# A macaron transformer layer on one core: moved work around TensorE's pauses, and the first three score units of batch 0 inside the first feed-forward stage

## The chip, the cores and the metric

The kernel runs on one core of one Trainium2 chip. The metric is the device time of one execution in microseconds (us), from runs of the same program; lower is better. In the profile PE is TensorE's matmuls, PEld its weight loads, DVE is VectorE, ACT ScalarE, POOL GpSimd and SP SyncE, which here only issues DMAs.

## What is computed

x has the shape (4, 512, 256): four batches of 512 tokens with 256 channels. Three blocks follow one another, each on a layer norm of x and each added to x:

```python
x = x + 0.5 * ffn(layernorm(x))        # stage 0
x = x + attention(layernorm(x))
x = x + 0.5 * ffn(layernorm(x))        # stage 2, the same weights

# ffn, hidden width 704: W = (wq - 128) * scale per row
down(silu(gate(x)) * up(x))
# attention, 16 heads of 16 channels, 4 key/value heads, causal, rotary positions
q, k = rope(x @ Wq), rope(x @ Wk);  v = x @ Wv
softmax(q k^T / 4 + causal) v @ Wproj
```

## The kernel before

**Precision.** Everything is float32. For the large products each operand is split into a high part (a copy rounded for TensorE, made by ScalarE) and a low part (the difference, made by VectorE for x and by GpSimd for the hidden values), and `split3` (L434) sums two or three products of parts (L436, L438, L440). q and k are split in three bfloat16 parts, which stand under one another in 96 rows, so that a score is one matmul of 96 rows.

**Stage 0.** A chunk is one batch. `chunk(stage, c, ...)` on TensorE (L542) goes over six hidden tiles i: `gate_up` (gate and up, 8 products of 512 columns), then `down` of tile i-2 into two banks, the last two down tiles of a chunk behind the first gate_up of the next. A position in a chunk is written (c, i). For each hidden tile ScalarE does `silu` (L1185), VectorE `hidden` (the product, `hf`, L885), ScalarE `high_h` (`hh`, L1195), GpSimd `low_h` (`hl`, L1416); `down` waits for the last. After a chunk VectorE scales the down banks (`add_down`, delta, L869), GpSimd adds them to X (`add_rows`, L1437). The layer norm of the next chunk runs beside: VectorE `row_stats` (L793, L800) and `row_sums` (L806, L809), GpSimd `deviation` (mean and rstd, L1368 to L1371), VectorE `normalize` (L820), TensorE `transpose_x` (L473), ScalarE `high_x` (L1109), VectorE `low_x` (L826).

In chunks 1 to 3, attention's part of batch 0 (whose stage 0 result is ready after chunk 0) is mixed in at fixed positions: its norm and transposes (number `FIRST`, buffer xa which is ytok, bank tr_bank), three projections (`project_qkv`, tile 0 is k and v, tiles 1 and 2 are q), their copy `q_raw` (L1115), an exchange of halves by DMA (`swap`, `q_swap`), the rotary products (`rope` on GpSimd L1398, L1400, L1403; `first_q` on VectorE for tile 1, L893 to L904), and the splitting into bfloat16: `high_q` (ScalarE L1129), `rest_q` (GpSimd L1407), `middle_q` (ScalarE L1133), `low_q` (GpSimd L1411). GpSimd also makes the low parts of the projection weights there (`split_projections`, L1385, L1389).

**SyncE** (L381 to L417) carries out its list in order, each entry with its wait: `swap`, `write` (the three parts to a DRAM tensor `expand`, after low_q), `read_k` and `read_q(b, g)` (from there into kst and qst, in the score layout, after the write has landed), `max_rows(b, g)` (the row maxima, three DMAs of 4 KB, after `copy_max`). `q_in[g]`, `k_in` and `m_rows` are their semaphores.

**Attention.** `STEPS` is four slots (key/value groups) of 11 units. Each engine goes over all steps of batch b; in a step TensorE does one score unit of group (b, slot) (L636, and L641 adds the causal mask; units 0 to 2 are the first query tiles), one unit of `shifted` (L665, the scores again, transposed and with the maximum taken off) of the group two slots before, parts of `values` (L680) three slots before and of `outputs` (L691) four slots before. VectorE takes `row_max` (L996) and at a slot's end `split_max`; at (slot + 1, 5) TensorE transposes the maxima (`maxima`, L653) and ScalarE copies them (`copy_max`, mT, L1251). ScalarE's exponentials are L1259, GpSimd's masks L1467. Scores use a ring of four banks together with jobs of the neighbouring batches, at fixed steps (slot, i): transposes of x for batch b+2's or b+1's chunk (`X_AT`; L592), the projections of batch b+1 (`PROJECT_AT`), v (`V_AT`), and of batch b-1 y and the output projection. The rotary products and the splitting of batch b+1 are at `ROPE_AT`, `HIGH_AT`, `REST_AT`, `MIDDLE_AT`, `LOW_AT`. At (3, 9) GpSimd does the `deviation` and all four tiles of `normalize` (L1379) of the next x, which TensorE transposes at (0, 3) and (0, 5) of the next batch. Slots 0 and 1 of batch 0 have no exponentials, since these run two slots behind.

**The end of the last chunk of stage 0.** TensorE does gate(3,5), down 2 and down 3, the transposes of v, then

```python
                if following is None:
                    down(n, HT - 2, low)
```

and `down(.., HT - 1, ..)` (L580); attention starts behind a wait for all of `h_done` (L753). GpSimd's `rest_q(0, 2)` and `low_q(0, 2)` stand at the start of attention, behind the row additions of chunk 3; ScalarE's `high_q(0, 2)` and `middle_q(0, 2)` as well.

## Time and profile before

| | us |
|---|---|
| median of 3 runs | 404.87 |
| lowest, highest | 400.84, 405.74 |
| the profiled execution: its own time | 401.78 |
| the profiled execution: span, first to last instruction | 399.8 |
| mean granted clock of TensorE in it | 0.952 |

The times in the rows are us from the start of the span. A row of the view in order of time gives start, duration, engine, line, operation, output and inputs, and in brackets the idle time of the engine ahead of it with the instruction that ended it. The granted clock is 1.00 at 2.4 GHz and 0.50 at 1.2 GHz. Stage 0 runs from about 25 to 112 us, attention to about 320, the last stage to the end.

### The profile page before, as it was taken

The numbers are of one execution on the slowest core, as the hardware profiler recorded it, in microseconds if no ns is written. First come the engines' busy times: TensorE is split into PE (matmuls) and PEld (weight loads), VectorE is DVE, ScalarE is ACT, GpSimd is POOL, SyncE is SP. The second block draws the span as 40 slices with busy tenths as digits, with TensorE's granted clock in tenths as the row PEclk, the third lists the DMA queues.
The fourth block names the chain that finished last, engine by engine and source line by source line (L and its number), as shares of the span: only waits on it lengthen the run. The fifth ranks groups of instructions, "written<-read, shape, count | busy, mean of one in ns | idle before, by whom it ended". The sixth has DMA issues, their size and how long they took to land.

```text
span 399.8 us, 6671 instructions
## 1 busy us (share of the span) xinstructions
PE 349.7 (87%) x2375; PEld 240.1 (60%) x2375; DVE 272.2 (68%) x555; ACT 214.2 (54%) x385; POOL 233.7 (58%) x267
## 2 busy tenths in 40 slices
PE   1889898979679685999989999999999899999991
PEld 1778777868556342555455554544555379888881
DVE  4867597865776895669857798588876454676522
ACT  2666443473321384567755676566656773454450
POOL 6125855977761678567784687843312453657652
PEclk9999898998966699899999999999999999999998
DMA  8900000212605342324432254402100000101011
GB/s 266 289 5 1 1 2 0 55 26 79 199 21 163 106 128 79 101 66 148 147 92 71 68 158 137 144 18 47 36 3 3 1 2 0 54 2 52 0 54 56
DMA packets 24322, 28.78 MB, mean 72 GB/s; under 512 B 5088, under 2 KB 20448, under 8 KB 24288
## 3 DMA queue, kind: packets, MB, share of 16 engines
q1 hardware_dynamic: 24288, 28.33, 23.8%
q8 instruction: 21, 0.34, 0.4%
q14 instruction: 13, 0.11, 0.1%
HBM read 13.44 MB, written 11.53 MB: 62 GB/s over the span
## 4 chain that ended last, share of the span: by engine, by line
PE 39%; POOL 18%; DVE 7%; ACT 7%; DMA 6%; issue 5%; SPq 4%; POOLq 0%; DVEq 0%; ACTq 0%
PE bank L436 12%; PE bank L438 8%; PE bank L680 5%; DMA q_swap<-q_raw 5%; PE bank L440 4%; POOL hl L1416 3%; PE bank L665 3%; POOL parts L1398 3%; ACT pT L1259 3%; POOL q_swap L1400 3%; SPq L378 3%; PE bank L636 3%; POOL q_swap L1403 3%; DVE mneg L996 3%; POOL xn L1379 2%
## 5 line engine op out<-in xcount | busy, mean ns | idle before, releaser
L996 DVE TENSOR_REDUCE mneg<-bank 128x1 f32<-128x384 f32 (+3 forms) x176 | 106.7, 636 | 39.4 <-PE bank L641 38.8
L1259 ACT ACTIVATE pT<-bank 128x512 f32<-128x512 f32 x160 | 89.9, 595 | 43.0 <-PE bank L665 42.8
L1416 POOL TENSOR_TENSOR hl<-hf,hh 128x512 fp32r<-128x512 f32 (+1 forms) x48 | 63.1, 1316 | 64.5 <-ACT hh L1195 64.3
L636 PE MATMUL bank<-kst,qst 96*128 96x128 bf16 (+3 forms) x256 | 66.1, 319 | 7.7 <-DMA qst<-expand 3.1
L1467 POOL TENSOR_SCALAR_AFFINE_SELECT pT<-pT 128x512 f32<-128x512 f32 x64 | 39.8, 637 | 54.5 <-ACT pT L1259 54.4
L665 PE MATMUL bank<-qst,kst 99*128 99x512 bf16 (+3 forms) x256 | 61.3, 304 | 6.5 <-ACT pT L1259 4.0
L885 DVE SCALAR_TENSOR_TENSOR hf<-bank,s_gu,sg 128x512 f32<-128x512 f32 (+1 forms) x48 | 35.6, 744 | 37.8 <-ACT sg L1185 24.6
L436 PE MATMUL bank<-dh,hh 128*128 128x256 f32 (+1 forms) x192 | 49.1, 290 | 10.5 <-POOL hl L1416 10.5
L636 PEld LDWEIGHTS bank<-kst,qst 96*128 96x128 bf16 x256 | 23.5, 103 | 50.1 <-DVE mneg L996 25.8
L1195 ACT ACTIVATE hh<-hf 128x512 fp32r<-128x512 f32 (+1 forms) x48 | 30.2, 630 | 37.5 <-DVE hf L885 37.4
L440 PE MATMUL bank<-dh,hl 128*128 128x256 f32 (+1 forms) x192 | 47.3, 281 | 0.0
L680 PE MATMUL bank<-pT,vtok 128*32 128x128 f32 (+3 forms) x512 | 47.1, 444 | 0.0
L436 PEld LDWEIGHTS bank<-dh,hh 128*128 128x128 f32 (+1 forms) x192 | 36.6, 190 | 14.4 <-POOL hl L1416 12.9
L1185 ACT ACTIVATE sg<-bank,s_gu 128x512 f32<-128x512 f32 (+1 forms) x48 | 32.8, 686 | 23.1 <-PE bank L438 21.5
L641 PE MATMUL bank<-causal_b,ident_b 128*128 128x128 bf16 (+2 forms) x176 | 45.1, 256 | 0.0
L440 PEld LDWEIGHTS bank<-dh,hl 128*128 128x128 f32 (+1 forms) x192 | 36.6, 191 | 1.1
L436 PE MATMUL bank<-qst,guh 128*128 128x512 f32 x88 | 36.9, 420 | 0.0
L438 PE MATMUL bank<-qst,guh 128*128 128x512 f32 x88 | 36.4, 414 | 0.0
L436 PE MATMUL bank<-xh,guh 128*128 128x512 f32 x88 | 36.2, 411 | 0.0
L438 PE MATMUL bank<-xl,guh 128*128 128x512 f32 x88 | 34.8, 395 | 0.0
L665 PEld LDWEIGHTS bank<-qst,kst 99*128 99x128 bf16 x256 | 20.0, 98 | 23.4 <-ACT pT L1259 13.2
L820 DVE TENSOR_SCALAR xn<-X,mean,rstd 128x256 f32<-128x256 f32 x32 | 23.0, 780 | 5.4 <-POOL rstd L1371 5.4
(147 smaller groups left out, 605.4 us busy)
## 6 DMA issues: line engine op xcount, KB each, us to landing
qst<-expand SPq DMA_DIRECT2D x16, 384.0 KB, 4.0
expand<-parts SPq DMA_DIRECT2D x12, 384.0 KB, 3.0
q_swap<-q_raw SPq DMA_DIRECT2D x24, 128.0 KB, 2.4
expand<-parts SPq DMA_DIRECT2D x12, 256.0 KB, 3.2
X<-L_attn_x_dram SPq DMA_DIRECT2D x1, 1536.0 KB, 9.5
expand<-parts SPq DMA_DIRECT2D x12, 128.0 KB, 3.5
kst<-expand SPq DMA_DIRECT2D x4, 384.0 KB, 3.6
out_dram<-X SPq DMA_DIRECT2D x3, 512.0 KB, 2.9
```

The costliest lines, as they stand in the source:

```text
L436: pe.matmul(acc, ah, bh, start=start, stop=False, skip_group_check=check)
L438: last = pe.matmul(acc, ah, bl, start=False, stop=(stop and al is None), skip_group_check=check)
L440: last = pe.matmul(acc, al, bh, start=False, stop=stop, skip_group_check=check)
L636: pe.matmul(acc[:, keys * a:keys * a + keys], qst[0:QROWS, 4 * g + h, P * j:P * j + P], kst[0:QROWS, b % 2, g, 0:keys], start=(a == 0), st ...
L641: pe.matmul(diagonal, ident_b[:, :], causal_b[:, 0:n, :], start=False, stop=True, skip_group_check=True).then_inc(s_ready, 1)
L665: last = pe.matmul(p_bank[w % P_BANKS][:, col:col + n], kst[0:QROWS + PARTS, b % 2, g, P * kt:P * kt + P], qst[0:QROWS + PARTS, 4 * g + h, ...
L680: last = pe.matmul(pv_bank[VW * h:VW * h + VW, P * kt:T], vtok[:, kt, g, :], pT[:, g % 2, u, col:col + T - P * kt], start=(kt == 0), stop= ...
L885: dve.scalar_tensor_tensor(hf[0:rows, i % 2, :], gu_bank[u][0:rows, :], s_gu[0:rows, s:s + 1], sg[0:rows, i % 2, :], ALU.mult, ALU.mult).t ...
L996: dve.tensor_reduce(mneg[:, g % 2, heads[0]:heads[-1] + 1, j], acc[:, 0:keys * len(heads)].rearrange("p (a k) -> p a k", k=keys), AX.X, AL ...
L1259: act.activation(pT[:, g % 2, i, :], p_bank[w % P_BANKS][:, :], ACT.Exp, scale=float(HD) ** -0.5).then_inc(exp_done, 1)
L1416: pool.tensor_tensor(hl[0:rows, i, :], hf[0:rows, i % 2, :], hh[0:rows, i, :].bitcast(F32), ALU.subtract).then_inc(hl_done, 1)
L1467: pool.affine_select(out=view, in_=view, compare_op=ALU.is_ge, fill=0.0, base=0, pattern=[[0, count], [1, P]], channel_multiplier=-1).then ...
```

## The change

Stage 0, VectorE: in chunk 0 row_stats of chunk 2 moves behind hidden(0,5), and its row_sums to chunk 1, behind hidden(1,0); normalize of chunk 2's x is cut in two pairs of tiles, behind hidden(1,1) and hidden(1,2). The stats, sums and normalize of `FIRST` move to (1,3), (1,5) and behind hidden(2,0), its transposes, high and low parts from (2,0) to (2,1), its first projection to (2,2). VectorE's rope of tile 1 goes from (2,5) to (2,3), with its rest and low part at (2,5) and (3,0). The norm of batch 1 moves from (3,3) and (3,5) to (3,1) to (3,4).

Stage 0, GpSimd: `deviation` stands ahead of the row additions, those of chunk 2's x and of FIRST one position later; the low part of the output projection's weights moves from (1,5) to (2,4); k's third rope step to (2,3), its rest to (2,5); rope of tile 2 to (3,1) and (3,2); `rest_q(0, 2)` and `low_q(0, 2)` ahead of the last row additions. ScalarE: `high_q` of tiles 0, 1, 2 at (2,5), (2,4), (3,4), both `middle_q` at (3,0).

TensorE: score units 0 and 1 of group 0, batch 0, stand ahead of down(3,4), unit 2 ahead of down(3,5); the first waits for q_in[0] and k_in. VectorE takes their maxima ahead of the last two `add_down`.

Attention: high, rest, middle and low of the next batch's q two units later (6, 7, 8, 9); row_sums in batch 0 at (0,8) instead of (1,5); SyncE's `read_q(b + 1, 0)` ahead of `max_rows(b, 2)`.

```diff
--- before.py
+++ after.py
@@ -84,32 +84,35 @@
-SUMS_AT, STATS_AT, AGGR_AT, DEVIATION_AT = (1, 5), [(2, 0), (2, 2), (2, 4), (2, 6)], (2, 8), (3, 9)
+FIRST_SUMS_AT, SUMS_AT, STATS_AT, AGGR_AT, DEVIATION_AT = (0, 8), (1, 5), [(2, 0), (2, 2), (2, 4), (2, 6)], (2, 8), (3, 9)
 X_AT = [(0, 3), (0, 5)]
 KV_TILE, Q_TILE = 0, 1
 PROJECT_AT = [(0, 7), (1, 2), (2, 2)]
 V_AT = [(0, 10)]
 ROPE_AT = [[(pos + 1, i) for i in range(3)] for pos in range(TILES)]
-HIGH_AT = [(pos + 1, 4) for pos in range(TILES)]
-REST_AT = [(pos + 1, 5) for pos in range(TILES)]
-MIDDLE_AT = [(pos + 1, 6) for pos in range(TILES)]
-LOW_AT = [(pos + 1, 7) for pos in range(TILES)]
+HIGH_AT = [(pos + 1, 6) for pos in range(TILES)]
+REST_AT = [(pos + 1, 7) for pos in range(TILES)]
+MIDDLE_AT = [(pos + 1, 8) for pos in range(TILES)]
+LOW_AT = [(pos + 1, 9) for pos in range(TILES)]
...
-FIRST_X_AT = (2, 0)
-FIRST_PROJECT_AT = [(2, 1), (2, 2), (2, 3)]
+FIRST_X_AT = (2, 1)
+FIRST_PROJECT_AT = [(2, 2), (2, 2), (2, 3)]
 FIRST_V_AT = (3, 5)
-FIRST_HIGH_AT = [(2, 4), (3, 0)]
-FIRST_MIDDLE_AT = [(3, 0), (3, 2)]
-FIRST_KV_AT = [(2, 2), (2, 2), (2, 2), (2, 4), (3, 0)]
-FIRST_Q_AT = [(2, 5), (2, 5), (2, 5), (3, 1), (3, 2)]
+FIRST_HIGH_AT = [(2, 5), (2, 4), (3, 4)]
+FIRST_MIDDLE_AT = [(3, 0), (3, 0)]
+FIRST_KV_AT = [(2, 2), (2, 2), (2, 3), (2, 5), (3, 0)]
+FIRST_Q_AT = [(2, 3), (2, 3), (2, 3), (2, 5), (3, 0)]
 PROJECTIONS_ACT_AT = [(0, 3), (0, 4), (1, 1)]
-PROJECTIONS_POOL_AT = [(1, 1), (1, 2), (1, 5)]
-FIRST_ROPE_AT = [(3, 3), (3, 4), (3, 5)]
+PROJECTIONS_POOL_AT = [(1, 1), (1, 2), (2, 4)]
+FIRST_ROPE_AT = [(3, 1), (3, 2), (3, 2)]
...
+SCORES_AHEAD = [(0, 0, i) for i in range(3)]
@@ -410,9 +413,9 @@
                 if following:
                     swap(b + 1, Q_TILE + 1)
                     write(b + 1, Q_TILE)
+                    read_q(b + 1, 0)
                 max_rows(b, 2)
                 if following:
-                    read_q(b + 1, 0)
                     write(b + 1, Q_TILE + 1)
@@ -538,6 +541,28 @@
                 if at == FIRST_PROJECT_AT[2]:
                     pe.wait_ge(raw_done[0], 1)
                     project_qkv(0, 2, tr_bank[0])
+
+            def score_unit(b, g, i):
+                acc = ring_bank(b, ("s", g, i))
+                j, heads = score_units()[i]
+                keys = P * (j + 1)
+                n = len(heads)
+                for a, h in enumerate(heads):
+                    pe.matmul(acc[:, keys * a:keys * a + keys],
+                              qst[0:QROWS, 4 * g + h, P * j:P * j + P], kst[0:QROWS, b % 2, g, 0:keys],
+                              start=(a == 0), stop=False, skip_group_check=True)
+
+                diagonal = acc[:, 0:keys * n].rearrange("p (a k) -> p a k", k=keys)[:, :, keys - P:keys]
+                pe.matmul(diagonal, ident_b[:, :], causal_b[:, 0:n, :], start=False, stop=True,
+                          skip_group_check=True).then_inc(s_ready, 1)
+
+            def first_scores(i):
+
+                if i == 0:
+                    pe.wait_ge(q_in[0], 16)
+                    pe.wait_ge(k_in, 16)
+                pe.wait_ge(h_done, PRIMED + HT * B - (1 if i < 2 else 0))
+                score_unit(0, 0, i)
...
             def chunk(stage, c, following, low, gated=0):
@@ -564,7 +589,12 @@
                     if i == 4 and following is not None and not early:
                         transpose_x(order(stage, c + 1))
                 if following is None:
+                    if stage == 0:
+                        first_scores(0)
+                        first_scores(1)
                     down(n, HT - 2, low)
+                    if stage == 0:
+                        first_scores(2)
...
                     if i == 0 and g == 0:
                         pe.wait_ge(k_in, 16 * (b + 1))
                     take_bank(b, ("s", g, i))
...
+                    score_unit(b, g, i)
...
                         key = JOBS.get((slot, i))
                         if key and present(key[0], b):
                             job(b, key)
-                        if present("s", b):
+                        if present("s", b) and (b, slot, i) not in SCORES_AHEAD:
@@ -904,25 +923,25 @@
                         dve.tensor_tensor(part[:, 2, :], rot, part[:, 1, :], ALU.subtract).then_inc(ql_done[Q_TILE], 1)
                 def first_batch(c, i):
-                    if (c, i) == (1, 2):
+                    if (c, i) == (1, 3):
                         dve.wait_ge(x_done, PRIMED + X_PER_CHUNK)
                         row_stats(FIRST, 0)
-                    if (c, i) == (1, 3):
+                    if (c, i) == (1, 5):
                         row_sums(FIRST, 0)
-                    if (c, i) == (1, 5):
-                        for t in range(NT):
-                            normalize_tile(FIRST, 0, t, xa)
-                    if (c, i) == (2, 1):
+                    if (c, i) == FIRST_X_AT:
+                        low_x(FIRST, xah, xal)
                         row_stats(order(0, B - 1), B - 1)
                         row_sums(order(0, B - 1), B - 1)
                     for step, at in enumerate(FIRST_Q_AT):
                         if (c, i) == at:
                             first_q(step)
-                    if (c, i) == (3, 3):
+                    if (c, i) == (3, 1):
                         row_stats(B + 1, 1)
+                    if (c, i) == (3, 2):
                         row_sums(B + 1, 1)
-                    if (c, i) == (3, 5):
-                        normalize(B + 1, 1)
+                    if c == 3 and i in (3, 4):
+                        for t in (2 * i - 6, 2 * i - 5):
+                            normalize_tile(B + 1, 1, t)
...
                     nx = None if following is None else order(stage, c + 1)
                     ahead = (stage == 0 and c == 0) or (stage > 0 and c < B - 2)
                     hidden(n, 0)
+                    if stage == 0 and c == 1:
+                        row_sums(nx, following)
+                    if stage == 0 and c == 2:
+                        for t in range(NT):
+                            normalize_tile(FIRST, 0, t, xa)
                     for p in range(2 if c > 0 else 0):
                         add_down(stage, c - 1, p)
-                        if p == 0 and stage == 0 and (c, 0) == FIRST_X_AT:
-                            low_x(FIRST, xah, xal)
+                    if stage == 0:
+                        first_batch(c, 0)
                     hidden(n, 1)
+                    if stage == 0 and c == 1:
+                        for t in range(2):
+                            normalize_tile(nx, following, t)
                     if first:
                         dve.wait_ge(low_read, 4)
                         dve.tensor_reduce(low_rows[:, :], low_parts[:, :], AX.X, ALU.max).then_inc(low_rows_done, 1)
@@ -949,7 +976,10 @@
                     if stage == 0:
                         first_batch(c, 1)
                     hidden(n, 2)
-                    if following is not None and not first:
+                    if stage == 0 and c == 1:
+                        for t in range(2, NT):
+                            normalize_tile(nx, following, t)
+                    elif following is not None and not first:
                         normalize(nx, following)
                     if stage == 0:
                         first_batch(c, 2)
@@ -963,15 +993,13 @@
                     hidden(n, 4)
                     if following is not None:
                         low_x(nx, *x_parts(n + 1))
-                    if first:
-                        row_stats(nx + 1, c + 2)
-                    elif ahead:
+                    if ahead and not first:
                         row_sums(nx + 1, c + 2)
                     if stage == 0:
                         first_batch(c, 4)
                     hidden(n, 5)
                     if first:
-                        row_sums(nx + 1, c + 2)
+                        row_stats(nx + 1, c + 2)
                     if stage == 0:
@@ -1040,7 +1068,7 @@
                 def iteration(b):
                     for slot, i in STEPS:
-                        if present("s", b):
+                        if present("s", b) and (b, slot, i) not in SCORES_AHEAD:
                             row_max(b, slot, i)
                         key = JOBS.get((slot, i))
@@ -1051,13 +1079,15 @@
                             heads_out(b - 1, slot)
                         if present("x", b + 1):
                             n, c = b + B + 2, (b + 2) % B
-                            if (slot, i) == SUMS_AT:
+                            if (slot, i) == (SUMS_AT if b > 0 else FIRST_SUMS_AT):
                                 row_sums(n, c)
                             if (slot, i) in STATS_AT:
                                 tile_stats(c, STATS_AT.index((slot, i)))
                             if (slot, i) == AGGR_AT:
                                 aggregate(n)
...
+                for key in SCORES_AHEAD:
+                    row_max(*key)
                 for p in range(2):
                     add_down(0, B - 1, p)
@@ -1203,10 +1233,10 @@
                             copy_raw(0, pos, tr_bank[(0, 1, 0)[pos]])
                     if at == FIRST_V_AT:
                         copy_v(0, tr_bank[0])
-                    for pos in range(2):
+                    for pos in range(TILES):
                         if at == FIRST_HIGH_AT[pos]:
                             high_q(0, pos)
-                        if at == FIRST_MIDDLE_AT[pos]:
+                        if pos < 2 and at == FIRST_MIDDLE_AT[pos]:
                             middle_q(0, pos)
...
-                high_q(0, 2)
                 middle_q(0, 2)
@@ -1436,23 +1465,26 @@
                     rows = X[:, tiles(c, 2 * p, 2), :]
                     pool.tensor_tensor(rows, rows, delta[p][:, :, :], ALU.add).then_inc(x_done, 1)
-                deviations = {(0, 1): 1, (0, 5): 2, (1, 4): FIRST, (2, 1): B, (3, 4): B + 1} if stage == 0 else {(1, 5): 2 * B + 3}
+                deviations = {(0, 1): 1, (1, 0): 2, (1, 5): FIRST, (2, 1): B, (3, 2): B + 1} if stage == 0 else {(1, 5): 2 * B + 3}
                 def chunk(c):
                     for i in range(HT):
                         low_h(c + base, i)
+                        if (c, i) in deviations:
+                            deviation(deviations[(c, i)])
                         if i == 0 and c > 0:
                             for p in range(2):
                                 add_rows(c - 1, p)
                         if stage == 0 and (c, i) in PROJECTIONS_POOL_AT:
                             split_projections(PROJECTIONS_POOL_AT.index((c, i)))
-                        if (c, i) in deviations:
-                            deviation(deviations[(c, i)])
                         if stage == 0:
                             first_batch((c, i))
...
                 for c in range(1 if stage else 0, B):
                     chunk(c)
+                if stage == 0:
+                    rest_q(0, 2)
+                    low_q(0, 2)
                 for p in range(1 if stage else 2):
                     add_rows(B - 1, p)
@@ -1507,8 +1539,6 @@
                             deviation(b + B + 2)
                             normalize(b + B + 2, (b + 2) % B, B if b + 2 == B else 0)
-                rest_q(0, 2)
-                low_q(0, 2)
                 for b in range(B + 1):
...
```

## Rows read from the trace of the kernel before

**Rows 1.** the page: busy time of engines; granted clock in 40 slices
```profile
PE 349.7 (87%) x2375; PEld 240.1 (60%) x2375; DVE 272.2 (68%) x555; ACT 214.2 (54%) x385; POOL 233.7 (58%) x267
...
PEclk9999898998966699899999999999999999999998
```

**Rows 2.** stretches: busy PE, PEld, DVE, ACT, POOL; PEclk, DMA, GB/s
```profile
44.20:47.60 3.40, 3.40 (x9) 2.63 (x9) 1.39 (x3) 1.35 (x3) 3.20 (x3) 0.51 0.00 0
...
165.00:306.00 141.00, 135.25 (x1121) 73.27 (x1119) 110.42 (x245) 91.28 (x178) 81.13 (x105) 1.00 0.28 81
```

**Rows 3.** TensorE in order of time: start, us, what [idle before <-releaser]
```profile
42.32 0.38 PE L436 MATMUL bank<-dh,hh 64*128 64x256 f32 x1 [1.42 <-POOL hl L1416]
...
65.05 0.47 PE L473 MATMUL bank<-ident,ytok 128*128 128x128 f32 x1 [0.96 <-DVE ytok L820]
...
89.90 0.38 PE L436 MATMUL bank<-dh,hh 64*128 64x256 f32 x1 [2.56 <-POOL hl L1416]
...
109.97 0.58 PE L436 MATMUL bank<-dh,hh 64*128 64x256 f32 x1 [2.71 <-POOL hl L1416]
...
113.86 0.42 PE L641 MATMUL bank<-causal_b,ident_b 128*128 128x256 bf16 x1
...
118.38 0.34 PE L636 MATMUL bank<-kst,qst 96*128 96x384 bf16 x1 [1.92 <-DVE xl L1029]
...
136.12 0.61 PE L665 MATMUL bank<-qst,kst 99*128 99x512 bf16 x1 [1.72 <-DMA qst<-mT]
...
153.83 0.34 PE L665 MATMUL bank<-qst,kst 99*128 99x384 bf16 x1 [1.85 <-ACT pT L1259]
...
160.45 0.40 PE L636 MATMUL bank<-kst,qst 96*128 96x128 bf16 x2 [3.10 <-DMA qst<-expand]
...
213.45 0.30 PE L592 MATMUL bank<-ident,xn 128*128 128x128 f32 x1 [0.57 <-POOL xn L1379]
```

**Rows 4.** VectorE in order of time
```profile
61.65 3.35 DVE L820 TENSOR_SCALAR ytok<-X,mean,rstd 128x256 f32<-128x256 f32 x4 [1.33 <-POOL rstd L1371]
...
87.19 1.53 DVE L898 TENSOR_TENSOR q_swap<-parts,q_swap 128x512 f32<-128x512 f32 x1
```

**Rows 5.** GpSimd in order of time, chunks 1 to 3
```profile
62.81 1.38 POOL L1389 TENSOR_TENSOR wpl<-pT,wph 128x512 fp32r<-128x512 f32 x1
...
84.55 1.30 POOL L1416 TENSOR_TENSOR hl<-hf,hh 128x512 fp32r<-128x512 f32 x1 [2.42 <-ACT hh L1195]
85.80 2.37 POOL L1407 TENSOR_TENSOR q_swap<-q_swap,parts 128x512 f32<-128x512 f32 x1
88.14 1.71 POOL L1416 TENSOR_TENSOR hl<-hf,hh 64x512 fp32r<-64x512 f32 x1
...
94.36 1.16 POOL L1411 TENSOR_TENSOR parts<-q_swap,parts 128x512 bf16<-128x512 f32 x1
```

**Rows 6.** SyncE's issues, and the DMA view: KB each, us to landing
```profile
105.34 0.86 SPq L372 DMA_DIRECT2D qst<-expand  x2
...
qst<-expand SPq DMA_DIRECT2D x1, 384.0 KB, 4.1
...
q_swap<-q_raw SPq DMA_DIRECT2D x2, 128.0 KB, 4.1
```

**Rows 7.** ScalarE in order of time
```profile
116.48 0.63 ACT L1133 ACTIVATE parts<-q_swap 128x512 bf16<-128x512 f32 x1 [4.55 <-POOL q_swap L1407]
...
143.48 0.26 ACT L1251 ACTIVATE mT<-bank 48x128 bf16<-48x128 f32 x1
```

**Rows 8.** waits from 130 to 165 us: in total, times, longest
```profile
ACT parts L1129 <- POOL q_swap L1403: 6.4, 2, 3.2
```

**Rows 9.** GpSimd in order of time, attention
```profile
148.79 1.27 POOL L1398 TENSOR_TENSOR parts<-q_raw,cs 128x512 f32<-128x512 f32 x1 [1.08 <-DMA q_swap<-q_raw]
...
159.13 4.84 POOL L1379 TENSOR_SCALAR xn<-X,mean,rstd 128x256 f32<-128x256 f32 x4
```

**Rows 10.** waits from 165 to 306 us
```profile
ACT parts L1129 <- POOL q_swap L1403: 10.0, 6, 2.7
```

11 lines of the change are left out of this document (removed).

## The prediction, made before the changed kernel was run

> **What bounds the kernel now.** I read the page first: TensorE is busy 87% of the span, no other engine above 68%, and its granted clock is full except in a few slices between 40 and 170 us [rows 1]. Then the busy time by stretches, cut where the clock falls: seven stretches at 0.50, which is the lower of the two levels (1.2 GHz): four of 3.3 to 3.4 us, at 44, 65, 92 and 160, and three of 6.7 to 6.8, at 109, 119 and 133, together 33.7; from 165 to 306 us, three batches of attention, the clock is 1.00 and TensorE is busy 135.25 of 141.00 us [rows 2]. Then TensorE's instructions in order of time, for what ended each pause ahead of them [rows 3]. The reader should see that between 40 us and the last stage every pause above 0.7 us lies ahead of 161, and that every stretch at the lower level begins within or shortly after such pauses. Like the rows shown are 1.11 at 120 and 1.40 at 133, behind VectorE, and 0.8 at 57, 63 and 106, behind GpSimd. Work at 1.2 GHz takes twice as long, so a stretch of 3.4 us costs 1.7 us wherever TensorE is the bound, and nothing where it waits for others. The bound of the part in question is thus a chain around TensorE: GpSimd's low parts (pauses at 42, 90 and 110), VectorE's normalising and row maxima (65, 118, 120, 133), a table of maxima carried by DMA (136), ScalarE's exponentials (154), a read of q (160).
>
> All sums are made on the profiled execution (span 399.8, its own time 401.78). The median of the runs shown is 3.09 above that, the fastest 0.94 below; I forecast on the profiled base and put the difference into the range. About 2% (8 us) is what a measurement of this kernel can tell from no change.
>
> **Chunks 0 to 2 of the first feed-forward stage.** VectorE's row_stats leaves the place ahead of hidden(0,5), which comes 0.6 earlier (39.0 for 39.56), and with it the low part that ended the pause at 42: 1.42 becomes about 0.85, and I count the stretch 44.2 to 47.6 as gone. Gain 0.6 + 1.7 = 2.3 (bounds 0 to 3.1). The stats are not saved: they stand behind hidden(0,5), beside TensorE's gate_up. Next, normalize_tile(FIRST) moves from chunk 1 to behind hidden(2,0), and the transposes behind gate_up(2,1) instead of ahead of it. But its rstd can't come before low_h(1,5), since deviation(FIRST) now follows that and waits for row_sums behind hidden(1,5). From gate_up(2,0) on I get: TensorE at the transposes at 62.4, the four tiles done at 63.6 (3.35 us for four [rows 4]), then a wait for low_x of about 0.9 ahead of the two projections. So pauses of 0.75 and 0.96 give way to 1.2 and 0.9, and only the 0.8 at 57 and the half-clock stretch go. Gain 1.9 (bounds 0 to 4), 4.2 in all.
>
> At the end of chunk 2 the old pause of 2.56 is GpSimd's: rest_q(0,0) took 2.37 and low_h(2,5) behind it 1.71, where like operations at 94.36 and 84.55 took 1.16 and 1.30 [rows 5]. The change puts rest_q behind low_h(2,5), but places split_projections(2) (1.38, at 62.81) at (2,4), ahead of it, and VectorE's three rope products at (2,3), which make hidden(2,4) some 2 us late. I get low_h(2,5) done at 85.0 with TensorE there at 83.95: the pause is 1.05. The last down tile of chunk 2, 1.17 us from its first product at 89.90, ends at 86.1 for 91.07: 5.0 us gained. Bounds: 0, if the order on GpSimd only trades one wait for another, to 9, if the pauses and clock losses of this part all go.
>
> The Trainium skill ("SBUF — State Buffer", Who interferes with whom) says that a VectorE instruction with two SBUF inputs and a GpSimd instruction that reads SBUF hold each other off, whoever came first. The trace agrees: the rows of 85.80 and 88.14 run beside VectorE's rope products, of which the sum at 87.19 took 1.53 [rows 4]. By this rule the three products at (2,3), now beside GpSimd's own rope, would hold GpSimd up by some 1.2 us each, 3.6 together, and the sum below would be 398.9.
>
> **The scores ahead: the new wait.** first_scores(0) waits for q_in[0] and k_in, and queued behind it on TensorE are down(3,4) and down(3,5), the end of the stage. In the trace, K's low part ended at 95.52 (94.36 + 1.16 [rows 5]); SyncE then writes K, waits for it, reads it, writes q, waits, and issues read_q at 105.34, which lands 4.1 later [rows 6], so q is there 14.0 us after K's low part, transfers one after another. The change leaves K's low part at (3,0), behind add_rows; ScalarE's two middle_q now stand ahead of high_h(3,0), and the first waits for rest_q. I get rest_q 86.2, both middles 87.4, high_h 88.0, low_h 89.3, two row additions 91.8, low_q 93.0: only 2.5 us gained of 5.0. q lands at 107.0. TensorE would be there at about 104 (down(3,3) itself late, as GpSimd's rope of the third tile now runs at (3,1) and (3,2)), so it waits some 3 us, and is at the lower level after that. Three score units and two down tiles at mixed clock are 5.0: done at 112.0, where the kernel before had both done at 114.28 (113.86 + 0.42 [rows 3]). Gain here 2.3 (bounds: -4, if K's chain gains nothing and GpSimd is late; +7, if q lands by the time TensorE arrives). This is less than the pauses before it promised: the pause of 2.71 at 110 is replaced by a wait for DMA.
>
> **Attention, batch 0.** ScalarE's wait of 4.55 ahead of middle_q(0,2) [rows 7] kept the copy of x and so low_x back, which ended the pauses at 118.38 and 120.11. In the change the rest is done before add_rows, and by about 108. Transposes at 112.0, two delta products 1.4, row maxima, low_x twice with a score unit and its maximum between: the projection of the next batch starts at 116.6 for 120.11, gain 3.5. The read of q's later groups no longer runs beside the swap of the next q_raw (beside it that swap took 4.1 [rows 6]), and the projection, 2.9 at 1.2 GHz (120.11 to its reader at 123.05), takes half of that at 2.4 GHz. row_sums goes to (0,8), where it costs VectorE the same, only earlier; I count nothing for it (bounds -1.4 to +1.4, the pause at 133). copy_max of group 0 no longer stands behind high_q, one of the two waits for rope of 3.2 each [rows 8]: its row transfers land at about 129.4, and slot 2 begins at 129.8 for 136.12. Gain 6.3. Slot 2 up to the second copy_max: a further 1.9 for the stretch 133 to 139.8, so 135.5 for 143.73. Gain 8.2 (bounds 3 to 13).
>
> From there GpSimd's chain sets the next batch, not TensorE: copy_max(0,1) at 143.48 [rows 7], three SyncE issues, the swap, rope from 148.79, high, rest, middle, low, masks, deviation, and four normalised tiles 159.13 to 163.97 [rows 9]. The change shifts high, rest, middle and low by two units, but the sum of this chain, 20.2 us, stays. read_q(1,0) ahead of max_rows(0,2) does take the 3.10 at 160 away, as it asks only for q's write, which is out long before, and ten score products; and ScalarE's other wait of 3.2 for rope, which made the 1.85 at 154, goes largely. But then TensorE stands at the transposes of x at about 151 and they are released at 156.0 (164.22 - 8.2): a pause of 5 us, one unit group further on. It takes the place of those two. And what follows it runs some 3.4 us at the lower level, now with TensorE as the bound: -1.7. Net 8.2 - 1.7 = 6.5.
>
> **Batches 1 to 3 and the second stage.** TensorE is the bound at full clock. ScalarE's waits for rope (10.0 us in six [rows 10]) cost it nothing visible, so moving them gains 0. low_q at (3,9) stands straight ahead of the deviation: the pause of 0.57 ahead of x at 213.45 [rows 3], and its like a batch later, could grow by 1.16 each, while the exponentials before it come about as much earlier. I take 0 (bounds +1 gained, 5.7 lost: two pauses of 1.16 and 1.7 of clock each). SyncE's queue: max_rows(b,2) now waits behind read_q, but its own mT comes later than that write in each batch. The last stage isn't touched: 0.
>
> Sum: 401.78 - 6.5 = **395.3 us**, 2.4% under the median before.
>
> **Rivals.** (a) Fewer half-clock stretches: the pauses of chunks 1 to 3 become short enough that only one stretch is left before slot 2, and q lands as TensorE arrives. For it: the pauses that I leave at 42, 62 and 84 are each near 1 us only, shorter than those at 90 and 110 that the lower level followed. Four more stretches at 1.7 give 6.8: 388.5. Against it: K's transfers are one after another. (b) The gain is given back later: low_q ahead of the normalising opens a pause at each of two batches, 2 x (1.16 + 1.7) = 5.7: 401.0, no change. For it: GpSimd's chain ended the pause at 213.45 already. Against: only 0.57 there. (c) The slower side: GpSimd is overloaded from (2,1) to (3,5). Ten of its operations and low parts ahead of K's low part run beside VectorE's two-input products and take 1.2 more each, as rest_q did: +12 us on the chain to q_in[0], and the two down tiles queue behind that wait: 395.3 + 12 = 407.3. It is slower than before once K's low part ends later than 93.0 + 9.6 = 102.6. Against: of GpSimd's rows of that stretch before, few are longer than their like. (d) first_scores doesn't fill a pause at all, since q isn't there; that is within my forecast.
>
> **Numbers.** Forecast 0.50, (a) 0.22, (b) 0.19, (c) 0.09. The forecast's own spread is 4 us each way. The range 388 to 403 takes in (a) and (b) and leaves most of (c) out. Faster by over 2% (below 396.8): most of (a), over half of the forecast: 0.49. Within 2%: 0.46. Slower by over 2% (above 413), the upper part of (c) and what I haven't seen: 0.05.
>
> **What would show it.** Right: the pause before the last down tile of chunk 2 is 0.5 to 1.5; K's low part ends near 93; TensorE waits 2 to 5 us for a read of q ahead of the score units, and the stage ends near 112; no pause of 3 us for q at the start of batch 1, but one of 3 to 6 for xn a few matmuls on; some 18 us for 33.7 at the lower level, most of it between 100 and 125. Wrong: no wait for q in the first stage (then my chain of K is too long), a start of batch 1 without a pause for xn, or any pause above 1.5 us between 165 and 306 in the place of the trace before.

## The result and the profile after

The changed kernel took 399.29 us (median of 20 runs, 395.81 to 406.21) beside 400.89 for the kernel before (20 runs, 398.56 to 407.1): ratio 0.9945, 95% interval [0.9918, 0.9972]. It is faster, by about half a per cent, where 1.6% (395.3 of 401.78) was forecast on the profiled base and 2.4% against the median then shown. Here and below the times are medians of all runs, while the ratios leave out the slow ones (over 1.5% above the fastest of their kernel), and the profiled execution of the changed kernel is one of those. It took 405.14 us, span 403.2, mean granted clock 0.948; the spans of the kernel's 20 runs go from 393.8 (clock 0.973) to 404.3 (0.948). So its places and waits are read below against the trace before, but its total is not, and what it shows is held against the trace of p2_read_q_behind_max_rows below. That kernel is the changed one but for the place of one DMA on SyncE's list, and its profiled execution has a span of 396.0 at clock 0.968.

The page of the changed kernel, first engines' busy time, then the granted clock (as [rows 1]):

```profile
PE 349.1 (87%) x2360; PEld 237.4 (59%) x2375; DVE 276.0 (68%) x555; ACT 216.0 (54%) x385; POOL 232.7 (58%) x267
...
PEclk9999999999579977899888999999999999999997
```

The lower clock has left the stretch up to 100 us, and there is a new one just past the middle. The stretches (as [rows 2]):

```profile
102.00:115.60 13.60, 10.37 (x48) 8.22 (x48) 5.26 (x9) 2.65 (x5) 6.38 (x6) 0.50 0.46 153
139.00:145.80 6.80, 6.03 (x23) 2.19 (x24) 4.23 (x9) 2.67 (x5) 6.05 (x7) 0.54 0.62 196
156.60:163.40 6.80, 5.09 (x22) 2.37 (x23) 2.30 (x5) 1.48 (x3) 2.99 (x5) 0.50 0.03 11
165.00:306.00 141.00, 130.51 (x1062) 72.07 (x1070) 109.36 (x227) 87.70 (x168) 79.80 (x103) 0.96 0.27 80
197.00:204.00 7.00, 5.82 (x28) 3.26 (x29) 3.17 (x7) 3.01 (x7) 1.20 (x2) 0.54 0.20 58
214.00:218.00 4.00, 3.88 (x18) 1.34 (x19) 2.09 (x5) 1.19 (x2) 1.40 (x3) 0.58 0.00 0
```

Kept to the stretches of 0.50 themselves, there are at the lower level (1.2 GHz) 13.6 + 6.8 + 6.8 + 6.8 + 3.4 = 37.4 us, for 33.7 before (the rows of 0.54 and 0.58 take in some full clock at their ends). The row of 165 to 306 is the one to compare with [rows 2]: TensorE is busy 130.51 us where it was 135.25, at clock 0.96 for 1.00.

TensorE in order of time (as [rows 3]); L439 is L436 of before, L551 is L636, L684 is L665, L622 is L592:

```profile
41.91 0.38 PE L439 MATMUL bank<-dh,hh 64*128 64x256 f32 x1 [0.90 <-POOL hl L1445]
...
84.36 0.39 PE L439 MATMUL bank<-dh,hh 64*128 64x256 f32 x1 [1.33 <-POOL hl L1445]
...
101.35 0.39 PE L439 MATMUL bank<-dh,hh 128*128 128x256 f32 x1 [2.92 <-POOL hl L1445]
...
106.80 0.61 PE L551 MATMUL bank<-kst,qst 96*128 96x128 bf16 x4 [3.01 <-DMA qst<-expand]
...
117.31 0.47 PE L439 MATMUL bank<-xh,w3h 128*128 128x512 f32 x1 [1.11 <-DVE xl L1057]
...
139.77 0.61 PE L684 MATMUL bank<-qst,kst 99*128 99x512 bf16 x1 [1.44 <-DMA qst<-mT]
...
158.31 1.09 PE L622 MATMUL bank<-ident,xn 128*128 128x128 f32 x4 [5.05 <-POOL xn L1408]
...
195.81 0.34 PE L551 MATMUL bank<-kst,qst 96*128 96x384 bf16 x1 [1.10 <-DVE mneg L1024]
...
198.18 1.09 PE L622 MATMUL bank<-ident,ytok 128*128 128x128 f32 x4 [1.75 <-DVE ytok L1051]
...
214.12 0.63 PE L622 MATMUL bank<-ident,xn 128*128 128x128 f32 x4 [1.66 <-POOL xn L1408]
...
266.26 0.63 PE L622 MATMUL bank<-ident,xn 128*128 128x128 f32 x4 [1.50 <-POOL xn L1408]
```

The same work, the transposes of the next batch's x, stands at 158.31, 214.12 and 266.26. Before, its first row was at 164.22, 213.45 [rows 3] and here:

```profile
164.22 0.38 PE L592 MATMUL bank<-ident,xn 128*128 128x128 f32 x2
...
262.29 0.52 PE L592 MATMUL bank<-ident,xn 128*128 128x128 f32 x3 [0.56 <-POOL xn L1379]
```

So the change leads by 5.9 us, then trails by 0.7, then by 4.0, and the span ends 3.4 later (403.2 for 399.8). 6.6 us are given back in one batch, 3.3 in the next. In the kernel of p2 the same transposes start at 155.71, 206.78 and 258.92: 8.5, 6.7 and 3.4 us ahead of the trace before, so 1.8 and 3.3 are given back there. A part of the 6.6 is thus not in every trace of this work. The reader should look there: between 158 and 214 three pauses above 1 us (1.10, 1.75, 1.66) and a lower stretch of 6.8 stand where the trace before had one pause of 0.57 and full clock. What ended the first two is VectorE. Its instructions there, in order of time (L1034 to L1040 are `split_max`, L1006 to L1012 before), and GpSimd's:

```profile
191.84 0.60 DVE L1034 CAST mpart<-mneg 128x16 bf16<-128x16 f32 x1
192.47 0.17 DVE L1036 TENSOR_TENSOR m_rest<-mneg,mpart 128x16 f32<-128x16 f32 x1
192.68 1.23 DVE L1038 CAST mpart<-m_rest 128x16 bf16<-128x16 f32 x1
193.95 1.20 DVE L1040 TENSOR_TENSOR mpart<-m_rest,mpart 128x16 bf16<-128x16 f32 x1
```

```profile
190.66 1.16 POOL L1440 TENSOR_TENSOR parts<-q_swap,parts 128x512 bf16<-128x512 f32 x1
191.78 0.64 POOL L1499 TENSOR_SCALAR_AFFINE_SELECT pT<-pT 128x512 f32<-128x512 f32 x1
192.36 0.24 POOL L1509 COPY vtok<-v_new 128x64 f32<-128x64 f32 x1
192.62 1.27 POOL L1427 TENSOR_TENSOR parts<-q_raw,cs 128x512 f32<-128x512 f32 x1
193.85 1.27 POOL L1429 TENSOR_TENSOR q_swap<-q_swap,cs 128x512 f32<-128x512 f32 x1
```

And in the kernel before, VectorE, then GpSimd:

```profile
196.08 0.28 DVE L1006 CAST mpart<-mneg 128x16 bf16<-128x16 f32 x1
...
196.60 0.17 DVE L1010 CAST mpart<-m_rest 128x16 bf16<-128x16 f32 x1
196.81 0.17 DVE L1012 TENSOR_TENSOR mpart<-m_rest,mpart 128x16 bf16<-128x16 f32 x1
```

```profile
193.23 1.16 POOL L1411 TENSOR_TENSOR parts<-q_swap,parts 128x512 bf16<-128x512 f32 x1 [0.74 <-ACT parts L1133]
...
197.44 1.28 POOL L1398 TENSOR_TENSOR parts<-q_raw,cs 128x512 f32<-128x512 f32 x1 [1.11 <-DMA q_swap<-q_raw]
```

The four instructions on 16 columns depend on one another, and `maxima` on TensorE and VectorE's next `row_max` come behind them. One takes 0.17 us, and 1.2 when a rope product of GpSimd (1.27) begins just before it. Each of the two long ones ends as the product beside it does: 192.68 + 1.23 = 193.91 for 192.62 + 1.27 = 193.89, and 195.15 for 193.85 + 1.27 = 195.12. This agrees with the Trainium skill ("SBUF — State Buffer", Who interferes with whom): a VectorE cast in its two-port mode, or a tensor_tensor with both inputs in SBUF, and a GpSimd instruction that reads SBUF exclude each other, and whoever comes first has the ports for its whole instruction. In the kernel of p2 one of the four is stretched in batch 1 (1.12 us at 189.51) and two in batch 2 (1.19 and 1.20). Before, low_q of the last position stood 2.85 us ahead of split_max, and rope waited 1.11 us for its swap, by which time the four instructions were over. With low_q two units later, it ends as split_max begins, rope has no wait left for its swap, and starts in the middle of it. The groups of the whole run, kept apart by form, say the same (busy us, mean ns), of the kernel before and then of the changed one:

```profile
L1012 DVE TENSOR_TENSOR mpart<-m_rest,mpart 128x16 bf16<-128x16 f32 x16 | 3.4, 210 | 0.6
```

```profile
L1040 DVE TENSOR_TENSOR mpart<-m_rest,mpart 128x16 bf16<-128x16 f32 x16 | 5.8, 362 | 0.6
```

### The profile page after: what moved, and what is told of

It reads as the page before. It is cut to its first block, busy times and chain, and to the rows that moved or that the text cites. A ratio compares the mean times of both kernels' runs of the same rounds, so it can differ in the third digit from the quotient of the medians.

```text
span 403.2 us, 6656 instructions
## 1 busy us (share of the span) xinstructions
PE 349.1 (87%) x2360; PEld 237.4 (59%) x2375; DVE 276.0 (68%) x555; ACT 216.0 (54%) x385; POOL 232.7 (58%) x267
## 4 chain that ended last, share of the span: by engine, by line
PE 46%; DVE 12%; POOL 11%; issue 5%; DMA 4%; ACT 3%; SPq 1%; POOLq 0%; ACTq 0%; DVEq 0%
PE bank L439 9%; PE bank L699 9%; PE bank L551 6%; PE bank L684 6%; PE bank L441 6%; DVE mneg L1024 5%; PE bank L443 4%; POOL xn L1408 3%; DMA expand<-parts 3%; PE bank L622 3%; POOL hl L1445 2%; PE bank L556 2%; POOL parts L1440 1%; DVE xn L839 1%; POOL rstd L1400 1%
## 5 line engine op out<-in xcount | busy, mean ns | idle before, releaser
L551 PE MATMUL bank<-kst,qst 96*128 96x128 bf16 (+3 forms) x256 | 66.0, 317 | 7.9 <-DVE mneg L1024 4.1
L684 PE MATMUL bank<-qst,kst 99*128 99x512 bf16 (+3 forms) x256 | 63.1, 312 | 4.4 <-DMA qst<-mT 2.1
L439 PE MATMUL bank<-dh,hh 128*128 128x256 f32 (+1 forms) x192 | 50.5, 296 | 7.9 <-POOL hl L1445 7.9
L551 PEld LDWEIGHTS bank<-kst,qst 96*128 96x128 bf16 x256 | 22.9, 100 | 52.8 <-DVE mneg L1024 24.9
L699 PE MATMUL bank<-pT,vtok 128*32 128x128 f32 (+3 forms) x512 | 50.4, 471 | 0.0
L443 PE MATMUL bank<-dh,hl 128*128 128x256 f32 (+1 forms) x192 | 48.6, 286 | 0.0
L439 PEld LDWEIGHTS bank<-dh,hh 128*128 128x128 f32 (+1 forms) x192 | 37.3, 194 | 12.4 <-POOL hl L1445 10.2
L556 PE MATMUL bank<-causal_b,ident_b 128*128 128x128 bf16 (+1 forms) x161 | 38.9, 242 | 0.0
L443 PEld LDWEIGHTS bank<-dh,hl 128*128 128x128 f32 (+1 forms) x192 | 37.5, 195 | 1.1
L439 PE MATMUL bank<-xh,guh 128*128 128x512 f32 x88 | 35.7, 406 | 0.0
L439 PE MATMUL bank<-qst,guh 128*128 128x512 f32 x88 | 35.1, 399 | 0.4 <-DVE qst L845 0.4
L441 PE MATMUL bank<-qst,guh 128*128 128x512 f32 x88 | 34.6, 393 | 0.0
L684 PEld LDWEIGHTS bank<-qst,kst 99*128 99x128 bf16 x256 | 21.5, 101 | 18.9 <-ACT pT L1289 6.7
```

The costliest lines, as they stand in the source:

```text
L439: pe.matmul(acc, ah, bh, start=start, stop=False, skip_group_check=check)
L441: last = pe.matmul(acc, ah, bl, start=False, stop=(stop and al is None), skip_group_check=check)
L443: last = pe.matmul(acc, al, bh, start=False, stop=stop, skip_group_check=check)
L551: pe.matmul(acc[:, keys * a:keys * a + keys], qst[0:QROWS, 4 * g + h, P * j:P * j + P], kst[0:QROWS, b % 2, g, 0:keys], start=(a == 0), st ...
L556: pe.matmul(diagonal, ident_b[:, :], causal_b[:, 0:n, :], start=False, stop=True, skip_group_check=True).then_inc(s_ready, 1)
L684: last = pe.matmul(p_bank[w % P_BANKS][:, col:col + n], kst[0:QROWS + PARTS, b % 2, g, P * kt:P * kt + P], qst[0:QROWS + PARTS, 4 * g + h, ...
```

## The experiments

Each kernel was compared with the kernel before on the same chip, with 6 to 12 executions each. The kernel before had a median of 401.4 to 401.73 in the three sets.

**Undoing one part of the change at a time.** First the shift of the query tiles' splits by two units:

```diff
-HIGH_AT = [(pos + 1, 6) for pos in range(TILES)]
-REST_AT = [(pos + 1, 7) for pos in range(TILES)]
-MIDDLE_AT = [(pos + 1, 8) for pos in range(TILES)]
-LOW_AT = [(pos + 1, 9) for pos in range(TILES)]
+HIGH_AT = [(pos + 1, 4) for pos in range(TILES)]
+REST_AT = [(pos + 1, 5) for pos in range(TILES)]
+MIDDLE_AT = [(pos + 1, 6) for pos in range(TILES)]
+LOW_AT = [(pos + 1, 7) for pos in range(TILES)]
```

> The changed kernel, but with high, rest, middle and low of the next batch's q back at units 4, 5, 6, 7 of their slot. Theory 1 (the gain of the first stage is taken back at the transposes of the next x, released by GpSimd's normalising, and the shift makes that chain longer): the pauses ahead of those transposes, 5.05, 1.66 and 1.50 us in the changed kernel, shrink by about 1.2 each, the last two to 0.5, and the time falls by 2 to 5 us against the changed kernel (ratio to the kernel before 0.983 to 0.990). Theory 2 (the wait for q in the first stage takes the gain): no change, ratio 0.994. Theory 3 (the shift is what helped, by taking ScalarE's waits for rope away): 2 to 4 us slower than the changed kernel, ratio about 1.00.

398.18 us, 0.9923 [0.9889, 0.9957], no different from the changed kernel's 0.9945 by these intervals: the 2 to 5 us that the first theory asked for did not come. The profile did change as it has to if the shift makes the pauses of batches 1 and 2: the pause ahead of the first transposes is 3.26 for 5.05, there is no pause of 0.6 us or more from 158 to 314 us, TensorE busy 134.96 us at clock 1.00 in the stretch of 165 to 306. But batch 0 got pauses of 2.96 (for the table of maxima, 129.95) and 1.86 (for the exponentials, 147.66) that the shift had removed. The shift thus moves waits from batch 0 to the others.

Then the score units ahead:

```diff
-SCORES_AHEAD = [(0, 0, i) for i in range(3)]
+SCORES_AHEAD = []
...
-                    if stage == 0:
-                        first_scores(0)
-                        first_scores(1)
                     down(n, HT - 2, low)
-                    if stage == 0:
-                        first_scores(2)
```

> The changed kernel with all its moves, but the three score units back at the start of attention, and their maxima with them. Theory 1: the stage's last two down tiles no longer queue behind the read of q, so that the stage ends 1 to 2 us earlier, but the score units cost 1.5 behind it; what sets the next batch is GpSimd's chain, so the time changes by less than 1.5 us (ratio 0.991 to 0.998). Theory 2 (the wait for q in front of the down tiles takes the gain): 3 to 6 us faster than the changed kernel, ratio 0.980 to 0.987. If the score units ahead are what gains: slower than the changed kernel by 1.5 to 3 us, ratio about 1.00.

397.79 us, 0.986 [0.9823, 0.9898]: some 0.8%, about 3 us, better without them by the ratios, whose intervals do not overlap (by the medians of all runs 0.5%). TensorE in order of time in this kernel:

```profile
100.94 0.39 PE L439 MATMUL bank<-dh,hh 128*128 128x256 f32 x1 [2.91 <-POOL hl L1440]
105.27 0.38 PE L439 MATMUL bank<-dh,hh 64*128 64x256 f32 x1 [1.53 <-POOL hl L1440]
106.75 0.58 PE L551 MATMUL bank<-kst,qst 96*128 96x128 bf16 x4 [0.29 <-DMA qst<-expand]
...
113.26 0.54 PE L439 MATMUL bank<-xh,w3h 128*128 128x512 f32 x1 [1.12 <-DVE xl L1052]
```

q is there at the same time as in the changed kernel, 106.75 for 106.80, but TensorE does the two last down tiles while it comes, and the next batch's projection starts at 113.26 for 117.31. Not all of these 4 us are the units': this trace is at the lower level for 6.8 us from 102 to 117, that of the changed kernel for 13.6. In the kernel with the wait of rope below, which has the units ahead and 3.4 us at the lower level there, the projection starts at 115.05. The units ahead do not fill the pause; they put the down tiles behind a wait of 3.01 us.

Then GpSimd's normalising of the next batch two units earlier, ahead of the last low_q:

```diff
-FIRST_SUMS_AT, SUMS_AT, STATS_AT, AGGR_AT, DEVIATION_AT = (0, 8), (1, 5), [(2, 0), (2, 2), (2, 4), (2, 6)], (2, 8), (3, 9)
+FIRST_SUMS_AT, SUMS_AT, STATS_AT, AGGR_AT, DEVIATION_AT = (0, 8), (1, 5), [(2, 0), (2, 2), (2, 4), (2, 6)], (2, 8), (3, 7)
```

> The changed kernel with GpSimd's deviation and normalising of the next x at (3,7), behind rest_q of the third tile, instead of (3,9), behind its low_q; two masks and one low_q (1.23 + 1.16 us) then come after it. Theory 1: the three pauses ahead of the transposes of x fall from 5.05, 1.66, 1.50 to about 2.7, 0, 0, and the time by 4 to 7 us, with fewer stretches at the lower clock level; ratio 0.978 to 0.985. Theory 2: no change, 0.994.

396.86 us, 0.9878 [0.9832, 0.9925], some 0.7% better, less than the first theory's 0.978 to 0.985 and with an interval that overlaps the changed kernel's a little. The pause at the first transposes is 2.64 for 5.05, the later ones ahead of transposes are gone; the pauses at mneg and ytok stay, as they should (1.12 and 1.76 in batch 1), and one of 1.57 for mneg is new at 255.63:

```profile
151.88 0.63 PE L622 MATMUL bank<-ident,xn 128*128 128x128 f32 x4 [2.64 <-POOL xn L1408]
```

And further, at (2, 10), with position 2 of the query tiles put behind it:

```diff
+FIRST_SUMS_AT, SUMS_AT, STATS_AT, AGGR_AT, DEVIATION_AT = (0, 8), (1, 5), [(2, 0), (2, 2), (2, 4), (2, 6)], (2, 8), (2, 10)
...
+HIGH_AT = [(1, 6), (2, 6), (3, 9)]
+REST_AT = [(1, 7), (2, 7), (3, 9)]
+MIDDLE_AT = [(1, 8), (2, 8), (3, 10)]
+LOW_AT = [(1, 9), (2, 9), (3, 10)]
```

> The changed kernel with GpSimd's deviation and normalising at (2,10), ahead of the third tile's rope, and that tile's high, rest, middle and low at (3,9), (3,9), (3,10), (3,10). The four tiles are then ready 6 us earlier. Theory 1: no pause ahead of the transposes of x in any batch, 8.2 us of pauses gone and with them two or more stretches at the lower level; 8 to 11 us faster than the changed kernel, ratio 0.967 to 0.975. Theory 2: no change. If GpSimd's masks or the third tile come late in their turn, the waits move to values or to the read of q, and less than 4 us is gained.

394.24 us, 0.9768 [0.9714, 0.9823], 1.8% better than the changed kernel, where 2.0 to 2.8% was expected: no pause for xn at all. A pause of 2.17 that ends at 154.63 is what is late next: it is for ScalarE's copy `hf`, which stands behind high_q and middle_q, and these had waited 2.05 for rope and 1.78 for rest_q.

**The stretched instructions.** This kernel is the changed one with a wait more: rope of tiles 1 and 2 waits until VectorE has split the maxima of the slot before, as that of tile 0 did already. It takes no work away.

```diff
-                    if nb > 0 and pos == KV_TILE:
-                        pool.wait_ge(ml_done, PRIMED + KV * (nb - 1) + 1)
+                    if nb > 0:
+                        pool.wait_ge(ml_done, PRIMED + KV * (nb - 1) + pos + 1)
```

> The changed kernel with one wait more: GpSimd's rope of tile 1 and 2 starts only when VectorE's split_max of the slot before is done, as that of tile 0 does already. In the changed kernel's trace two of split_max's four small operations (128x16, elsewhere 0.17 us) took 1.23 and 1.20 at 192.68 beside GpSimd's rope, and 1.20 and 1.20 at 237.35, and pauses of 1.10, 1.76, 1.09 and 0.84 us of TensorE follow. Theory 1 (the two engines hold each other off, and the shift of low_q has moved rope onto split_max): the four operations are back at 0.17 to 0.6, these pauses fall by 3 us in sum, and with fewer stretches at the lower level the time falls by 2 to 4 us; ratio to the kernel before 0.985 to 0.990. Rival (the pauses come from ScalarE's later copies or from the score ring): no change or 1 us slower for the added wait, 0.994 to 0.997.

395.35 us, 0.9832 [0.9793, 0.9871], 1.1% better than the changed kernel, a little more than the first theory gave (0.985 to 0.990), and its interval lies clear of that one's. VectorE, then GpSimd, where the changed kernel's rows above were:

```profile
187.28 0.60 DVE L1034 CAST mpart<-mneg 128x16 bf16<-128x16 f32 x1
187.91 0.17 DVE L1036 TENSOR_TENSOR m_rest<-mneg,mpart 128x16 f32<-128x16 f32 x1
188.12 0.17 DVE L1038 CAST mpart<-m_rest 128x16 bf16<-128x16 f32 x1
188.32 0.17 DVE L1040 TENSOR_TENSOR mpart<-m_rest,mpart 128x16 bf16<-128x16 f32 x1
```

```profile
188.68 1.28 POOL L1427 TENSOR_TENSOR parts<-q_raw,cs 128x512 f32<-128x512 f32 x1 [0.65 <-DVE mpart L1040]
```

GpSimd waits 0.65 us, VectorE's chain of four is 1.21 us from first start to last end for 3.31, the pause at mneg is gone and the one at ytok is 0.84 for 1.75:

```profile
191.53 0.63 PE L622 MATMUL bank<-ident,ytok 128*128 128x128 f32 x4 [0.84 <-DVE ytok L1051]
```

The pauses for xn stay (1.48, and 1.49 a batch later), as they are GpSimd's. In the stretch of 165 to 306 us TensorE is busy 134.46 us at clock 0.99.

**One part of the change alone.** The shift, put into the kernel before (the four lines of e1_shift_undone, the other way round):

> The kernel before with nothing but high, rest, middle and low two units later. Theory 1: the pauses ahead of the transposes of x at the starts of batches 2 and 3 grow from 0.57 and 0.56 to about 1.6, rope meets split_max, and the time is 1 to 5 us above the kernel before, ratio 1.003 to 1.012, although ScalarE's waits for rope fall by half. Rival (the shift is a gain by itself, since exponentials no longer wait behind high_q): 0.990 to 0.997.

404.9 us, 1.0062 [1.0021, 1.0103]: slower, and with the same stretched instructions. Two of the four:

```profile
196.24 1.24 DVE L1010 CAST mpart<-m_rest 128x16 bf16<-128x16 f32 x1
197.52 1.20 DVE L1012 TENSOR_TENSOR mpart<-m_rest,mpart 128x16 bf16<-128x16 f32 x1
```

The moves of the first stage: the changed kernel without shift, units ahead and the earlier read of q (row_sums of batch 0 stays at (0, 8)):

> The changed kernel without the shift, without the read of q ahead of the maxima and without the scores ahead: only the moves inside the first stage (with row_sums of batch 0 at (0,8), and rest_q(0,2), low_q(0,2) ahead of the last row additions). Theory 1: these carry all of the gain; x of batch 1's successor is transposed about 5 us earlier than before, and nothing is given back later: ratio 0.982 to 0.988, better than the whole change. Rival (the gain needs the other three parts, as read_q would wait 3 us at the start of the next batch): 0.992 to 0.998.

394.72 us, 0.9823 [0.9783, 0.9863]. This part alone is worth more than three times the whole change. The same with the units ahead again:

```diff
-SCORES_AHEAD = []
+SCORES_AHEAD = [(0, 0, i) for i in range(3)]
```

> The moves of the first stage with the three score units ahead, and nothing else of the change (positions at i of 4 to 7, the read of q behind the row maxima as before). Without the units this stood at 0.982 of the time before; with the units and the read of q ahead of max_rows at 0.992. If the units are what costs the 1% (TensorE stands some 3 us for q_in[0] behind a pause of 2.9 us, where without the units it stands for 1.5 or 1.0 us): 0.991, with that pause of about 3 us before the first score unit in the profile. If the read of q's place is what costs: 0.983, for all that the pause is there.

397.5 us, 0.9892 [0.9854, 0.993]: 0.7% worse than without them, nearer to the first theory (0.991) than to the second (0.983), though the two kernels' intervals overlap from 0.9854 to 0.9863. The wait is there, TensorE's row:

```profile
108.02 0.61 PE L551 MATMUL bank<-kst,qst 96*128 96x128 bf16 x4 [3.39 <-DMA qst<-expand]
```

And the changed kernel with read_q back behind max_rows:

```diff
-                    read_q(b + 1, 0)
                 max_rows(b, 2)
                 if following:
+                    read_q(b + 1, 0)
```

> The changed kernel with read_q behind max_rows on SyncE's list as before. If that edit is worth nothing (the theory of the prediction: a read that lands earlier than its reader comes): within 0.3% of the changed kernel, 0.994 of the time before, and the pauses at 1.4 us ahead of q's transposes unchanged. If it costs (the swap's and the read's transfers fall beside others): 0.987 or lower.

397.74 us, 0.9909 [0.9873, 0.9944]. The interval overlaps the changed kernel's [0.9918, 0.9972]: the edit gains nothing, and whether it costs a few tenths of a per cent stays open. Its trace says why the earlier read gains nothing: with read_q behind max_rows, TensorE waits 2.09 us for q at the start of batch 1, and the pause for xn right behind it is 2.79 for 5.05. The two together are 4.88: the early read only lets TensorE reach the longer wait sooner, as the prediction said.

```profile
150.55 0.40 PE L551 MATMUL bank<-kst,qst 96*128 96x128 bf16 x4 [2.09 <-DMA qst<-expand]
...
155.71 0.90 PE L622 MATMUL bank<-ident,xn 128*128 128x128 f32 x4 [2.79 <-POOL xn L1408]
```

**Towards a better version.** The first stage alone with the early normalising, without the shift:

```diff
+FIRST_SUMS_AT, SUMS_AT, STATS_AT, AGGR_AT, DEVIATION_AT = (0, 8), (1, 5), [(2, 0), (2, 2), (2, 4), (2, 6)], (2, 8), (2, 10)
...
+HIGH_AT = [(1, 4), (2, 4), (3, 9)]
+REST_AT = [(1, 5), (2, 5), (3, 9)]
+MIDDLE_AT = [(1, 6), (2, 6), (3, 10)]
+LOW_AT = [(1, 7), (2, 7), (3, 10)]
...
+SCORES_AHEAD = []
...
-                    read_q(b + 1, 0)
                 max_rows(b, 2)
                 if following:
+                    read_q(b + 1, 0)
```

> The moves of the first stage alone, and the next batch's normalising at (2,10) with position 2 of the query tiles behind it. With the shift, the wait of rope and no units ahead the early normalising stood at 0.969; the first stage alone at 0.982. If the shift has no merit of its own even with the rope held back: 0.969 or lower (388 to 390 us), with no pause above 1 us in batches 1 to 3. If the shift, with rope behind split_max, earns something: 0.973 to 0.978.

393.25 us, 0.9794 [0.9764, 0.9824]: only 0.3% under the first stage alone, above both branches of the expectation. The pauses of batches 1 to 3 are gone, as it said, but batch 0 keeps one of 2.94 for the table of maxima and one of 2.11 for a read of q, with 10.2 us at the lower level around 150. The first of these the shift takes away (0.37 at that place in the changed kernel, 2.96 in e1_shift_undone, which lacks the shift), the second the earlier read of q (none in e1_shift_undone, 2.09 in p2_read_q_behind_max_rows, which has the shift). And with the shift, the earlier read of q and the wait of rope, no units ahead:

```diff
+FIRST_SUMS_AT, SUMS_AT, STATS_AT, AGGR_AT, DEVIATION_AT = (0, 8), (1, 5), [(2, 0), (2, 2), (2, 4), (2, 6)], (2, 8), (2, 10)
...
+HIGH_AT = [(1, 6), (2, 6), (3, 9)]
...
+SCORES_AHEAD = []
...
+                    if nb > 0:
+                        pool.wait_ge(ml_done, PRIMED + KV * (nb - 1) + pos + 1)
```

> The kernel with the normalising at (2,10) (measured at 0.977), with rope behind split_max as in the first kernel of this call, and without the scores ahead. If the three effects are separate, they add: 0.977 less 0.004 less 0.008, ratio 0.962 to 0.970. If they are one (all three only change what TensorE's clock happens to do), it stays at 0.974 to 0.980.

389.44 us, 0.9689 [0.9646, 0.9733], within the 0.962 to 0.970 of three effects that add, and faster than both kernels, with TensorE 136.15 us busy in the stretch of 165 to 306. It and the one before it differ by the shift, the place of the read of q and the wait, together 1.0%; which of the three brings it no run takes apart. Its longest pause left is 3.13, for ScalarE's exponentials at 148.36.

## Why the prediction was wrong

Forecast 395.3 us, and the changed kernel came in at 399.29. Up to the start of batch 1 most steps were there within a microsecond or two; the sum failed on the term for batches 1 to 3, which was set to 0.

**Chunks 0 to 2: places as said, some pauses not.** The pause at 42 is 0.90 (said: 0.85), those of chunk 2's start are 0.49 and 0.22 (said: 1.2 and 0.9, too long). The pause before the last down tile of chunk 2 is 1.33 (1.05), and that tile starts at 84.36 for 89.90: 5.5 us gained for 5.0. Of the 3.6 us that VectorE's rope products could have cost GpSimd here, the trace shows 0.8: beside them `hl` took 1.60 for 1.30 and GpSimd's own rope 1.75 for 1.27, while the third product of VectorE took 1.65 for 0.68; rest_q, now clear of them, took 1.16 where it had taken 2.37 [rows 5]. So it is luck that the sum with these 3.6 us, 398.9, lies next to the measured 399.29: what was lost was lost elsewhere.

**K's chain and the wait for q: as said.** K's low part, and SyncE's issues behind it:

```profile
91.11 1.17 POOL L1440 TENSOR_TENSOR parts<-q_swap,parts 128x512 bf16<-128x512 f32 x1
```

```profile
92.31 1.57 SPq L362 DMA_DIRECT2D expand<-parts  x3
97.03 0.34 SPq L367 DMA_DIRECT2D kst<-expand  x1
97.41 1.79 SPq L362 DMA_DIRECT2D expand<-parts  x3
102.99 1.25 SPq L375 DMA_DIRECT2D qst<-expand  x2
```

It ends at 92.28 (said: 93.0), q is there at 106.80 (107.0), and TensorE, there from 103.8 (104), waits 3.01 us (some 3). What the step did not ask is what the stage would be without the units: the sum booked 2.3 us of gain for a stage whose gain came from the other moves. e2_no_scores_ahead and p1_first_stage_and_scores put the units themselves at a loss of some 3 us.

**Batch 0: places right.** The projection starts at 117.31 (said: 116.6), the second copy of the maxima at 135.38 (135.5). The pause at x is 5.05 (5). It ends at 158.31 and not at 156.0 in the profiled execution: GpSimd's rest_q, 1.16 us at 148.22, waited 2.49 for ScalarE's high part, which the shift had put behind two more exponentials; before, it waited 0.15. But these exponentials in turn waited 2.24 for TensorE, which was at the lower level from 139 to 146. In the kernels of p2 and k1, with the same shift and 3.4 us at the lower level there, rest_q waited 1.13 and 0.95 and the transposes started at 155.71 and 154.47. So "20.2 us stays" was short by 0.8 or so, and the 8.2 us of this batch came in where TensorE was at full clock for longer. The 1.7 us for clock behind the pause were 3.4 us at the lower level in those two, as forecast, and 6.8 in the changed kernel's trace.

**Batches 1 to 3: the step that failed.** I took "0 (bounds +1 gained, 5.7 lost)". The starts of the transposes of x in batches 1, 2 and 3, and in brackets the lead over the kernel before:

| kernel (its profiled execution) | batch 1 | batch 2 | batch 3 | at 1.2 GHz, 40 to 320 us |
|---|---|---|---|---|
| before | 164.22 | 213.45 | 262.29 | 34 |
| changed | 158.31 (5.9) | 214.12 (-0.7) | 266.26 (-4.0) | 37 |
| p2: read of q as before | 155.71 (8.5) | 206.78 (6.7) | 258.92 (3.4) | 20 |
| e1: shift undone | 157.97 (6.3) | 209.02 (4.4) | 257.85 (4.4) | 17 |
| k1: rope behind split_max | 154.47 (9.8) | 204.64 (8.8) | 253.20 (9.1) | 17 |
| f3: first stage alone | 156.41 (7.8) | 205.69 (7.8) | 255.64 (6.7) | 14 |

From batch 1 to batch 3 the changed kernel gave back 9.9 us in its profiled execution, and p2, all but the same kernel, 5.1, of which 1.7 are the clock behind the pause at x that the forecast had counted. k1 gave back 0.7. The cause that was in no term is thus `split_max` held up by rope: 2.1 us in batch 1 (3.31 less 1.21) and the like in batch 2 of the changed kernel, with 6.8 us at the lower level behind the pauses of 1.10 and 1.75 that this made in batch 1 (the traces of f1, e2 and e3 have the same two pauses and the same 6.8 us behind them; that of p2 has only the second pause, and full clock); k1_rope_behind_split takes it away and gains 1.1%, and f1_shift_alone brings it into the kernel before, with the later low_q, for 0.6% more time. The cause that rival (b) names, low_q straight ahead of the normalising, made the pauses that it named: those for xn are 1.66 and 1.50 for 0.57 and 0.56, 1.1 and 0.9 more each, as the 1.16 of that bound said. But they are not what cost most: in k1 both are still there (1.48 and 1.49), and e3_norm_at_3_7, which takes them away, gives back 3.5 us all the same (leads of 12.3, 9.9 and 8.8 us); by its places its 0.7% come from the shorter pause at the start of batch 1. I had named the rule that fits the stretched instructions, and applied it only to the three products in chunk 2; the shift's own neighbours, the instructions that come beside rope once low_q ends later, I did not look at.

As a whole the shift neither gains nor loses clearly (e1_shift_undone): what it takes away in batch 0 it gives back in batches 1 and 2. Of the 1.2% between the whole change and the moves of the first stage alone, 0.7% are the units ahead.

**The clock: near in one execution, far off in another.** "Some 18 us for 33.7" was 37.4 in the profiled execution, 13.6 of it right behind the pauses of 2.92 and 3.01 at 101 and 107, and some 20 in that of p2. The kernel with the rope wait, which up to 115 us does the same, has pauses of 2.84 and 3.11 there and only two stretches of 3.4 us up to then, one before and one after them:

```profile
86.20:89.60 3.40, 3.40 (x10) 2.60 (x9) 2.28 (x5) 1.74 (x4) 2.49 (x2) 0.52 0.00 0
106.20:109.60 3.40, 3.40 (x20) 2.69 (x17) 1.55 (x3) 0.63 (x1) 1.56 (x2) 0.59 0.14 55
```

The spans of the changed kernel's 20 runs lie 10.5 us apart for the same program, the shorter ones at the higher clocks. The 4 us each way that I gave the forecast's own case are less than this spread, since its stretches were counted in one execution.

Of the rivals, (b) came nearest: 401.0 and no change, with the gain given back where it said, though mostly by another cause than the one it named. (c), GpSimd overloaded, did not happen. What stays open: whether the move of read_q costs a little, what the move of row_sums in batch 0 does (no run takes it out), and why at nearly the same pauses one execution falls for 13.6 us and another for 3.4.

## What to carry to other kernels

When instructions of one engine are moved, list what comes to stand beside them on the engines that share something with it, in every repetition of the loop and not only where the change was made: a chain of VectorE instructions of 0.17 us each can take 1.2 per instruction beside GpSimd's, and a wait on the engine with slack, 0.65 us where it is shown, was worth 1% of the kernel. Work moved ahead of other work pays only if its inputs come earlier than that work's: three score units ahead of two down tiles waited for q while the down tiles could have run. And where parts of a change pull in different ways, time each alone: here the moves of the first stage were worth 1.8%, and the rest of the change, the units ahead above all, gave two thirds of it back. And a trace shows one execution: before a pause or a stretch at the lower clock is put down to a change, look for it in the trace of a kernel that is nearly the same.

## What the runs showed of the hardware that was not expected

The instructions of VectorE on 128x16, 0.17 us, took 1.12 to 1.24 beside GpSimd's 128x512 products of 1.27, both the cast and the tensor_tensor, in batches 1 and 2; with rope behind them 0.17 again, but for the first of the four, 0.60 beside a mask of GpSimd (0.64). Two such instructions, one after the other, made TensorE wait 1.10 us although VectorE is busy only 68% of the span.

The same program ran at a mean granted clock from 0.948 to 0.973, and its span followed: 10.5 us between the two.
